# A two-layer graph attention network with expert routing on one core: the attention columns of the first weights by TensorE, the edge counts and lists beneath the first stage

### What does this kernel compute?

```python
def gat_conv(x, src, dst, W, att_src, att_dst, bias):
    h = (x @ W).reshape(N, HEADS, HID)              # N = 10000, HEADS = 4, HID = 256
    a_src = jnp.sum(h * att_src, axis=-1)
    a_dst = jnp.sum(h * att_dst, axis=-1)
    e = jax.nn.leaky_relu(a_src[src] + a_dst[dst], NEG_SLOPE)
    ...                                             # softmax over the edges of each node
    out = jax.ops.segment_sum(alpha[:, :, None] * h[src], dst, num_segments=N)
    return out.reshape(N, HEADS * HID) + bias
x = x + fc(relu(gat2(relu(gat1(layernorm(x))))))    # W1 512x1024, W2 1024x1024, fc 1024x512
x = x + expert_ffn(layernorm(x))                    # 8 experts, tokens chosen after 8 Sinkhorn rounds
```

### Which lines change?

The W1 pieces go to four buffers instead of two, so all four and the first x tiles are loaded without waiting. Instead of DVE multiplying and summing rows, PE transposes the pieces and multiplies them by the attention vectors. For W2 the multiplying and summing moves from POOL to DVE, one instruction a step. The one-hot columns are made four a tile instead of two, in two instructions instead of three, so counting ends at step 40; the tables and the edge lists of 32 tiles follow in the first stage. The scatter no longer copies its columns first. Attention rows are stored in parts during the stages. Batches at the start of a layer have 2, 2, 3, 3, 4, 5, 7 tiles, then 8, and POOL gathers for four tiles before the first neighbour rows instead of for two, then three tiles a step.

```diff
-BATCHES = [(0, 2), (2, 2), (4, 3)] + [(t, 8) for t in range(7, NT, 8)]
+BATCHES = [(0, 2), (2, 2), (4, 3), (7, 3), (10, 4), (14, 5), (19, 7)] + [(t, min(8, NT - t)) for t in range(26, NT, 8)]
+LISTS = [(t, min(8, NT - t)) for t in range(0, NT, 8)]
+PER_STEP = 4
+COUNT_STEPS = (EC + PER_STEP - 1) // PER_STEP
+LIST_STEP = COUNT_STEPS + 4
+LISTED = 32
+ATT_STORES = [[(50, 0, 24), (54, 24, 48), (62, 48, 60), (70, 60, 68), (77, 68, 75), (NT + 1, 75, NT)],
+              [(24, 0, 23), (48, 23, 46), (66, 46, 64), (74, 64, 72), (78, 72, 76), (NT + 1, 76, NT)]]
...
@@ SyncE, first stage
             for n in range(KD):
-                if n >= 2:
-                    sp.wait_ge(w_hi_done, n - 1)
-                    sp.wait_ge(w_lo_done, n - 1)
-                sp.dma_start(staged(n, W1), piece_of(W1, n)).then_inc(w_in[n % 2], 16)
...
+                sp.dma_start(stage[:, n, :].rearrange("p (k n) -> p k n", n=H), piece_of(W1, n)).then_inc(w_in[n], 16)
...
+            def att_store(n, part):
+                _, a, b = ATT_STORES[n][part]
+                sp.dma_start(att_rows[n][a * P:b * P, :].rearrange("(t p) a -> p t a", p=P), att[n][:, a:b, :]).then_inc(att_stored, 16)
...
+                if 0 <= i - LIST_STEP < LISTED:
+                    list_of(i - LIST_STEP)
             all_steps(step, 4, 1)
-            sp.wait_ge(parts_ready, 2)
-            sp.dma_start(att_rows[0].rearrange("(t p) a -> p t a", p=P), att[0][:, 0:NT, :]).then_inc(att_stored, 16)
+            sp.wait_ge(h1_right, NT)
+            att_store(0, len(ATT_STORES[0]) - 1)
...
@@ GpSimd
-                pool.tensor_copy(pos_col[:, slot, :], e_pos[:, bass.ds(2 * k + c, 1)]).then_inc(col_copied, 1)
-                pool.tensor_copy(row_col[:, slot, :], e_row[:, bass.ds(2 * k + c, 1), :].rearrange("p o w -> p (o w)")).then_inc(col_copied, 1)
...
+            for c in range(EC):
+                if c >= 4:
+                    pool.wait_ge(scattered[c % 4], 16 * (c // 4))
+                pool.indirect_dma_start(out=packed, out_offset=bass.IndirectOffsetOnAxis(ap=e_pos[:, c:c + 1], axis=0),
+                                        in_=e_row[:, c, :], in_offset=None, bounds_check=packed_end, oob_is_err=False).then_inc(scattered[c % 4], 16)
...
-                for m in range(2 if w is W2 else 0):
-                    pool.tensor_tensor(prod[:], stage[:, n % 2, :], att_vec[:, m, :], ALU.mult)
...
-                for t in range(2):
+                for t in range(4):
                     att_of(t, src_ok, src_att)
                     att_of(t, dst_ok, dst_att)
+                if n == 0:
+                    pool.memset(near_h[:], 0.0)
+                    pool.memset(near_q[:], 0.0)
+                    pool.memset(x_plus[:], 0.0)
+                    pool.drain()
                 rows_of(0)
                 rows_of(1)
-                for t in range(2, 7):
-                    att_of(t, src_ok, src_att)
-                    att_of(t, dst_ok, dst_att)
+                done = 4
                 for i in range(-2, NT + 1):
-                    if i < 1:
-                        for t in ((7, 8, 9), (10, 11, 12), (13, 14))[i + 2]:
...
+                    upto = min(i + 14, 3 * i + 12) + 1
...
+                    for t in range(done, upto):
+                        att_of(t, src_ok, src_att)
...
@@ ScalarE, TensorE
+                for half in range(2):
+                    act.wait_ge(w_turned, 2 * n + half + 1)
+                    if n >= 1:
+                        act.wait_ge(wa_summed, 2 * n - 1 + half)
+                    act.activation(prod[:, half * 512:half * 512 + 512], bank(1 + half), ACT.Copy).then_inc(w_copied, 1)
...
+                    for j in range(4):
+                        c = (4 * half + j) * P
+                        mm = pe.transpose(bank(1 + half)[:, j * P:(j + 1) * P], stage[:, n, c:c + P], ident[:])
...
+                        mm = pe.matmul(bank(3)[:, to:to + 2], prod[:, q * P:(q + 1) * P], att_cols[:, :, q], start=(j % 2 == 0), stop=(j % 2 == 1))
...
@@ VectorE
-                dve.wait_ge(w_in[n % 2], 16 * (n // 2 + 1))
-                dve.wait_ge(att_in[0], 32)
-                for m in range(2):
-                    dve.tensor_tensor(prod[:], stage[:, n % 2, :], att_vec[:, m, :], ALU.mult)
-                    dve.drain()
-                    dve.tensor_reduce(wa_f[0][:, n, m * HEADS:(m + 1) * HEADS], prod[:].rearrange("p (h c) -> p h c", h=HEADS), AX, ALU.add)
-                    dve.drain()
                 dve.wait_ge(w_hi_done, n + 1)
-                dve.tensor_tensor(w1_lo[:, n, 0:H], stage[:, n % 2, :], w1_hi[:, n, 0:H].bitcast(F32), ALU.subtract)
...
+            def late_columns(n):
...
+                if n % 2 == 0:
...
+                    dve.tensor_tensor(prod[:], stage[:, late % 2, :], att_vec[:, m, :], ALU.mult)
...
+                else:
+                    dve.tensor_reduce(wa_f[:, k, m * HEADS:(m + 1) * HEADS], prod[:].rearrange("p (h c) -> p h c", h=HEADS), AX, ALU.add)
...
-                for u in range(2):
-                    j, slot = bass.ds(2 * t.n + u, 1), 2 * t.s + u
-                    dve.tensor_scalar(hot_lo[:, slot, :], iota[:], e_lo[:, j], None, ALU.is_equal)
-                    dve.tensor_scalar(hot_hi[:, slot, 0:TT], iota[:, 0:TT], e_hi[:, j], e_self[:, j], ALU.is_equal, ALU.mult)
-                    dve.tensor_scalar(hot_hi[:, slot, TT:2 * TT], iota[:, 0:TT], e_hi[:, j], e_other[:, j], ALU.is_equal, ALU.mult)
+                for u in range(columns_of(t.n)):
+                    j, slot = PER_STEP * t.n + u, PER_STEP * t.s + u
+                    dve.tensor_scalar(hot_lo[:, slot, :], iota[:], e_lo[:, j:j + 1], None, ALU.is_equal)
+                    dve.tensor_scalar(hot_hi[:, slot, :], iota_code[:], e_code[:, j:j + 1], None, ALU.is_equal)
...
+                if i == -1:
+                    att_columns()
+                late_columns(i - COUNT_STEPS - 6)
+                if i == COUNT_STEPS:
+                    count_nodes()
+                if i == COUNT_STEPS + 2:
+                    count_tiles()
+                for k, (a, m) in enumerate(LISTS):
+                    if a + m <= LISTED and LIST_STEP + a + m + 1 == i:
+                        index(k)
             all_steps(step, 3, 1)
```

More of the change, by code:

```diff
@@ L140, in gnn_ffn_kernel @@
         fc_lo = sbw("fc_lo", [P, KH * D], F32R)
+        ix = sbw("ix", [P, 2, NT, 2], I32)
+        at_tile = sbw("at_tile", [P, 2, NT])
+        at_wide = sbw("at_wide", [P, NT])
+        off_tile = sbw("off_tile", [P, 2, NT])
+        off_half = sbw("off_half", [P, NT])
+        drop = sbw("drop", [P, 2, NT])
+        src_ok = sbw("src_ok", [P, 2, NT, 1], I32)
+        dst_ok = sbw("dst_ok", [P, 2, NT, 1], I32)
+        src_half = sbw("src_half", [P, NT, 1], I32)
+        part_no = sbw("part_no", [P, 1], I32)
+        half_int = sbw("half_int", [P, 1], I32)
+        half_no = sbw("half_no", [P, 1])
+        half_step = sbw("half_step", [P, 1])
+        ix_got = [sem("ix_got0"), sem("ix_got1")]
+        index_ready = sem("index_ready")
+        table_ready = sem("table_ready")
         early = ExitStack()
@@ L151, in gnn_ffn_kernel @@
         wa_lo = [w[:, :, H:WIDE] for w in (w1_lo, w2_lo)]
-        stage = sbe("stage", [P, 2, H])
-        att_vec = sbe("att_vec", [P, 2, H])
+        stage = sbe("stage", [P, 4, H])
+        att_vec = stage[:, 2:4, :]
+        att_cols = sbe("att_cols", [P, 2, KH])
+        att_rows_in = sbe("att_rows_in", [2 * KH, P])
         prod = sbe("prod", [P, H])
-        wa_f = [sbe(f"wa{n}_f", [P, k, 2 * HEADS]) for n, k in ((1, KD), (2, KH))]
+        wa_f = sbe("wa_f", [P, KH, 2 * HEADS])
         e_src = sbe("e_src", [P, EC], I32)
@@ L196, in gnn_ffn_kernel @@
         edges_in = sem("edges_in")
-        w_in = [sem("w_in0"), sem("w_in1")]
+        w_in = [sem(f"w_in{n}") for n in range(KD)]
         late_in = [sem("late_in0"), sem("late_in1")]
@@ L201, in gnn_ffn_kernel @@
         att_in = [sem("att_in1"), sem("att_in2")]
+        att_turned = sem("att_turned")
+        att_ready = sem("att_ready")
+        w_turned = sem("w_turned")
+        w_copied = sem("w_copied")
+        wa_summed = sem("wa_summed")
+        wa_ready = sem("wa_ready")
+        wa_part = sem("wa_part")
         fill_done = sem("fill_done")
@@ L516, in stage_of @@
         def stage_of(b, stage):
[L518 to L523, removed]
+            if b < 3:
+                return ((-6, -5, -4, -3), (-4, -3, -2, -1), (-1, 0, 1, 1))[b][stage]
             return BATCHES[b][0] - 6 + stage
@@ L559, in _, with att_rows_late, list_of @@
                 sp.dma_start(e[EROWS:EROWS + 1, 0:EREST], given[EROWS * EC:E].rearrange("(o j) -> o j", o=1)).then_inc(edges_in, 16)
+            for m, a in enumerate((att_src1, att_dst1)):
+                sp.dma_start(att_rows_in[KH * m:KH * (m + 1), :], a.rearrange("h (q p) -> (h q) p", p=P)).then_inc(att_in[0], 16)
             for n in range(KD):
-                if n >= 2:
-                    sp.wait_ge(w_hi_done, n - 1)
```

(168 more changed lines are left out.)

190 lines of the change are left out of this document (47 added, 143 removed).

### Where does the old version spend its time?

The page is one execution under the profiler, slowest core; times in us unless marked ns, Lnnn a source line. Parts: engine busy times, 40 slices in busy tenths (PEclk is TensorE's granted clock), DMA queues, the critical chain, the costliest instruction groups (busy, mean ns, idle before and its releaser), DMA issues.

```text
span 3351.7 us, 51546 instructions
## 1 busy us (share of the span) xinstructions
PE 2839.5 (85%) x16913; PEld 2554.1 (76%) x16915; DVE 2346.9 (70%) x6269; ACT 917.8 (27%) x1787; POOL 1605.2 (48%) x1934
## 2 busy tenths in 40 slices
PE   3999988069999999999999259999999999126998
PEld 3999988059999999999999147777777777115777
DVE  6777887266766676676665368787888886687663
ACT  1222211012222222222221024444444443201333
POOL 5665676463344434444210566665655521004776
PEclk9999999579999999999999579999999999557999
DMA  3333334523344443443332535555555553204888
GB/s 108 124 127 130 122 125 142 46 75 109 105 114 119 116 115 97 118 114 111 119 115 65 55 102 166 165 167 167 162 160 173 156 171 122 101 0 84 142 143 136
DMA packets 219841, 401.06 MB, mean 120 GB/s; under 512 B 95634, under 2 KB 95886, under 8 KB 219576
## 3 DMA queue, kind: packets, MB, share of 16 engines
q1 hardware_dynamic: 139176, 262.47, 25.9%
q0 software_dynamic: 80400, 135.28, 17.9%
HBM read 291.24 MB, written 145.82 MB: 130 GB/s over the span
## 4 chain that ended last, share of the span: by engine, by line
PE 63%; DVE 16%; POOL 5%; issue 5%; DVEq 4%; DMA 4%; SPq 2%; ACT 1%; POOLq 0%; ACTq 0%
PE ps L1179 10%; PE ps L1181 9%; PE ps L1180 9%; PE ps L1190 4%; PE ps L1204 3%; PE ps L1191 3%; PE ps L1192 3%; PE ps L1142 3%; PE ps L1143 3%; PE ps L1144 3%; PE ps L1238 2%; PE ps L1240 2%; PE ps L1239 2%; POOL out_dram L926 2%; DMA att_rows<-att 1%
## 5 line engine op out<-in xcount | busy, mean ns | idle before, releaser
L1179 PE MATMUL ps<-w_hi,act_hi 128*128 128x344 f32 x1896 | 623.5, 329 | 0.0
L1180 PE MATMUL ps<-w_lo,act_hi 128*128 128x344 f32 x1896 | 607.0, 320 | 0.0
L1181 PE MATMUL ps<-w_hi,act_lo 128*128 128x344 f32 x1896 | 606.4, 320 | 0.0
L807 POOL DMA_INDIRECT near_h<-h_rows,src_ok x158 | 160.9, 1018 | 601.8 <-DVEq L1727 569.9
L807 POOL DMA_INDIRECT src_att<-att_rows,src_ok x316 | 308.2, 975 | 205.6 <-issue 95.4
L985 ACT ACTIVATE msg_hi<-near_h,alpha_t 128x256 fp32r<-128x256 f32 x632 | 269.9, 497 | 462.6 <-PE ps L1247 404.8
L1179 PEld LDWEIGHTS ps<-w_hi,act_hi 128*128 128x128 f32 x1896 | 357.8, 189 | 2.7
L1181 PEld LDWEIGHTS ps<-w_hi,act_lo 128*128 128x128 f32 x1896 | 357.5, 189 | 0.0
L1180 PEld LDWEIGHTS ps<-w_lo,act_hi 128*128 128x128 f32 x1896 | 357.4, 188 | 0.0
L807 POOL DMA_INDIRECT dst_att<-att_rows,dst_ok x316 | 314.0, 994 | 88.6 <-issue 88.6
L999 ACT ACTIVATE act_hi<-ps 128x1024 fp32r<-128x1024 f32 x158 | 162.0, 1025 | 675.9 <-PE ps L1204 675.9
(11 more groups left out here) (363 smaller groups left out, 6190.2 us busy)
## 6 DMA issues: line engine op xcount, KB each, us to landing
own<-h_rows SPq DMA_DIRECT2D x158, 512.0 KB, 4.2
h_rows<-h_out SPq DMA_DIRECT2D x79, 512.0 KB, 2.9
h_rows<-result SPq DMA_DIRECT2D x79, 512.0 KB, 5.3
x_in<-in_x_dram SPq DMA_DIRECT2D x78, 256.0 KB
x_plus<-in_x_dram SPq DMA_DIRECT2D x78, 256.0 KB, 3.8
out_dram<-result SPq DMA_DIRECT2D x78, 256.0 KB, 3.1
xn_rows<-result SPq DMA_DIRECT2D x78, 256.0 KB, 3.8
ew_raw<-in_L_ffn_experts_dram SPq DMA_DIRECT2D x8, 1024.0 KB, 12.8
```

Of the source, the lines that this page charges most:

```text
L807: pool.indirect_dma_start(out=to, out_offset=None, in_=rows_of, in_offset=bass.IndirectOffsetOnAxis(ap=index, axis=0), bounds_check=end, o ...
L1179: pe.matmul(cols, act_hi[:, g % 2, a], w2_hi[:, k, w], start=(k == 0), stop=False)
L1180: pe.matmul(cols, act_hi[:, g % 2, a], w2_lo[:, k, w], start=False, stop=False)
L1181: mm = pe.matmul(cols, act_lo[:, g % 2, a], w2_hi[:, k, w], start=False, stop=(k == KH - 1))
```

### How long did it take before?

| what | value |
|---|---|
| median of 3 runs | 3348.87 us (3346.18 to 3351.24) |
| profiled execution, its own time | 3353.46 us |
| its span | 3351.7 us |
| busy share of PE, DVE, POOL, ACT | 85%, 70%, 48%, 27% |
| PE busy, tenths of each fortieth of the span (83.8 us) | 3999988069999999999999259999999999126998 |
| one-hot column, mean of its three DVE instructions (L1482, L1483, L1484; 60 to 400 us) | 300, 356 and 361 ns |
| starts of four gathers in a row on POOL, from the chain | 1878.40, 1879.72, 1880.95, 1882.27 us |
| scatter of edge rows, L750, 60 to 400 us | 138 of them, 996 ns each, 118.9 us idle before them |

### What happened to the run time?

New time over old: 0.9671, so faster.

The changed kernel takes 3241.91 us (median of 4 runs, 3240.05 to 3244.22) where the kernel before takes 3350.05 us on the same chip (median of 4 runs, 3346.18 to 3352.08): a ratio of 0.9671, 95% interval 0.9659 to 0.9683. The forecast was 3244 us, 3205 to 3285. The profiled execution took 3243.26 us, with a span of 3241.5 us.

What follows compares the result with a forecast made beforehand. The change was taken to act where PE waits: at the start, in the first stage's second half and at both meetings. Savings of 20 + 20 + 45 + 20 = 105 us off 3349 gave 3244 us, range 3205 to 3285.

Steps and rivals of the forecast that it cites:

- fifth term: Starts of both layers: batches of other sizes are counted as nothing, as POOL's gathers until it is ahead stay as many.
- Start: Before the first products: sums on PE and x behind the weights bring the products from 53.81 to about 33, 20 us less.
- First stage: Second half of first stage: dropping POOL's tree sums and late one-hots gives about 25 us, less 5 charged; net 20 less.
- the 5 us that were charged: First 40 steps of the first stage: four columns a tile bring DVE close to the limit of a 6.3 us step.
- The estimate of 0.65 us a column: First 40 steps: DVE's four one-hot columns a tile take 0.65 us each, where two cost 1.0 each.
- Before layer one: First meeting: the 23.3 us store and SP's lists until 665.7 go beneath the stage; gap falls by about 45 us.
- POOL's 76 gathers: Before layer one: some 76 gathers at 1.29 us, 98 us, remain until POOL is ahead of PE.
- Before layer two: Second meeting: only the store of 22.05 us goes, gathers up to the fifth tile stay as many; 20 us less.
- The way to slower: First stage: one-hots, then late columns on DVE hold all 79 steps at 8 us, about 3368 us in all; chance 0.04.

### Why was the prediction right?

The main cause is that work was taken out of the two meetings of the engines and off the engines that PE waited for; PE's own work did not shrink (busy for 2839.5 us before and 2863.4 after, with the sums for W1 now among it). More than half of the gain lies in layer one, counted from the last product with W1 to the last with W2, meeting included: it went from 1260.2 to 1202.8 us, while PE is busy in it for 1150.7 us before and 1150.6 after, so the 57.4 us saved there are idle time. The start gave 17.9 us, the first stage (from the first to the last W1 product) 24.9, layer two (from the last W2 product to the last fc product) 13.1.

The forecast was a sum of four savings, 20 + 20 + 45 + 20 = 105 us, with a fifth term, the batches of other sizes, put at nothing. The kernel became 108 us faster by the medians and 110.2 in the profiled executions. The mechanisms of the four held in the main; the fifth term was wrong in both layers.

- **Start, 20 us forecast, 17.9 measured.** It was said that DVE's multiplying and summing and the late fetch of x hold the first products. The summing does: with it put back on DVE alone, the first product came at 47.9 instead of 35.6 us. The early x counts for little: fetched only behind the last low part of W1, as before, it cost 0.9 us, since its load then lay beside PE's sums and ACT began its first statistics at 26.26 instead of 25.39 us.

- **First stage, 20 us forecast, 24.9 measured.** It was said that POOL's additions for W2 and the one-hots of the later tiles make DVE lead, and that the denser one-hots cost 5 us back. With the W2 sums alone put back on POOL the stage grew from 504.1 to 536.9 us, longer than the 529.0 of before, though the last one-hot started at 309.0 us. PE's waits there are for DVE. How POOL slows DVE is seen in the timeline of the kernel before (start us, duration us, engine, line):

```profile
398.61 2.38 POOL L773 TENSOR_TENSOR prod<-stage,att_vec 128x1024 f32<-128x1024 f32 x1
...
399.33 1.68 DVE L1494 SCALAR_TENSOR_TENSOR ln_step<-ln_mv,ln_rstd 128x1 f32<-128x1 f32 x1
```

  An instruction on one column, 161 ns in the median of 79, takes 1.68 us and ends at 401.01, when POOL's ends (400.99). The Trainium skill, "SBUF — State Buffer", section "SBUF: two separate sides", says that the port pair that DVE and GpSimd share is an exclusive lock: of a DVE instruction with two inputs in SBUF, as this one has, and a GpSimd instruction that reads SBUF, the one that starts first has it for the whole instruction, and the other blocks. This trace agrees, within 0.02 us here. Over the first stage, 41 DVE instructions of the kernel with the sums back on POOL end within 0.1 us of the end of one of POOL's arithmetic instructions or casts and are at least 0.15 us longer than their line's median, by 49.7 us together; in the changed kernel it is 15 instructions and 19.3 us. In the changed kernel the same shows on a one-hot:

```profile
248.73 2.38 POOL L800 TENSOR_TENSOR fc_lo<-stage,fc_hi 128x1024 fp32r<-128x1024 f32 x1 [0.23 <-issue]
...
248.82 2.37 DVE L1542 TENSOR_SCALAR hot_lo<-iota,e_lo 128x128 bf16<-128x128 f32 x1
```

  POOL splits the fc weights and the first W2 pieces while one-hots are still made, and between 240 and 280 us PE is idle for 5.7 us. That is about the 5 us that were charged, but for another reason than the one given, DVE's own load: with the same four columns a tile PE is full from 50 to 200 us, and full again from 280 us on, when POOL rests (its split before that ended at 274.5). This is read from the trace; no run moved POOL's split away. The estimate of 0.65 us a column was too high, as successive one-hots start 0.20 to 0.22 us apart, so that a column takes about 0.42.

  Of the 24.9 us, 17 are idle time of PE (22.8 us of 529.0 before, 5.7 of 504.1 after). The other 8 are busy time, of which the forecast did not speak: the same 3307 matmuls took 506.2 us before and 498.4 after. In the part in which PE waited for DVE before, the granted clock stood at 0.50 (1.2 GHz) in three spells of 3.4 us, from 407.0, 451.4 and 519.7 us (in the 10 us ahead of each PE had been busy for 8.0 to 8.1); in the changed kernel it reads 1.00 throughout the stage. By an estimate from these spells (PE was busy for 10.1 of their 10.2 us, at half the clock) that is about 5 of the 8 us.

- **Before layer one, 45 us forecast, 57.4 measured.** It was said that the store of the attention rows (23.3 us) and SP's issuing of edge lists go beneath the stage and that POOL's 76 gathers remain. With the batches alone as before, layer one was 44.0 us shorter than in the kernel before, which is that forecast. With the store alone put back in one piece layer one was 21.8 us longer than in the changed kernel, with 24 of the lists alone put back behind the meeting 25.6. Of those lists only the first eight held POOL back, by 23 us.

- **Before layer two, 20 us forecast, 13.1 measured.** It was said that only the store goes. It lasts 4.5 instead of 22.05 us, and put back in one piece it made layer two 16.9 us longer. With the batches alone as before, layer two was 22.6 us shorter than in the kernel before; the new batches take 9.5 of it back.

- **The step that failed is "batches of other sizes I count as nothing".** With the order of POOL's first gathers that goes with them, they are worth 13.4 us in layer one and cost 9.5 in layer two; with the old batches the kernel took the same time in all (ratio 0.9668 instead of 0.9671). That POOL needs as many gathers until it is ahead was no argument for nothing, since with small batches PE has work earlier: its first W2 product came at 598.3 instead of 605.6 us, and in the 100 us from there it was busy for 92 us instead of 84. And a batch has a price on DVE, some 8 us in layer two (15.9 us more busy for two more batches): its instructions are as many for few tiles as for eight, and the costliest of them lasts 1.14 us in the mean with either list. That this price is what layer two loses, where PE is busy for 864 of 983 us, is argued from the place of the loss and not shown by a run. The two misses had opposite signs, so the total came out nearer than its terms; that is luck.

- **The way to slower** was that DVE would hold all steps of the first stage at 8 us. With the sums for W2 it is busy for 41.3 of 50 us at 450 us (29.0 with these sums on POOL), but POOL works for only 8 of the 50 there, and PE stays full, at 6.1 us a tile.

### What carries over to other kernels?

Before moving work between engines, ask what its present place does to its neighbours: POOL had time for its additions, and still they cost the stage 33 us (504.1 to 536.9), since DVE's instructions grew longer beside them and PE waited for DVE. Cut the span at the first and last product of each stage and compare stage by stage; a total can be right with two terms wrong against each other, as with the batches here. A cheap start is worth having in a stage in which PE is full once it runs; where another engine leads, count what each added unit costs that engine.

### What did the runs show that was not expected?

- The early x is worth next to nothing once PE makes the sums: 0.9 us, where a load and its issue, 5 to 7 us, had been expected. What it is worth beside sums on DVE was not measured by itself.
- Ten of the twelve part stores of attention rows lie beneath the stages. Those in the first stage cost nothing that can be seen: with whole stores it takes 505.0 us, with parts 504.1, and between 350 and 400 us, where the DMA share is 0.63 (0.46 with whole stores), PE is busy for 50.00 of 50 us. The two whole stores put back at the meetings cost 38.7 us.
- Put behind the meeting, 24 lists hold SP for an estimated 58 us (24 at 2.42 us), but only the first eight delay POOL's start, by 23 us: SP needs 2.42 us for a tile's list, POOL four gathers at 1.29 us for a tile's attention rows.
- Records of short DVE instructions in a row overlap: a one-hot's two records last 0.28 and 0.30 us in the median, and the next starts 0.19 to 0.22 us behind the start of each. Sums of mean durations overstate what a column costs; starts do not.
